# Merging grouped attention, the choice of experts and the sending of rows into one stage, one sequence at a time

## The edit

The stages of grouped attention, choice and sending become one stage, which takes one sequence (eight tiles) at a time: query sequence s against the keys 0 to s, whose K and V stay on the chip. Each engine walks through a fixed list of steps (`what.sequence.key`). Of the 36 q*k products, 15 stay on GpSimd (`Q`) and 21 go to VectorE (`D`), which also sums them; sums of GpSimd's products are `S`. The choice is made for each sequence (`RA`, `PL`, `RB`), with the counts so far carried along, and `SC` sends the rows of one tile. The normalized rows to be sent are kept for 5 sequences instead of 8. The loads of the weights of the last stage (`wm`, `wf`) move from the first stage into the expert stage, since their tile holds K, and a few small tiles, until then; rows of the residual are stored sequence by sequence during the stage. The step lists are cut here except for GpSimd's.

```diff
-        wm, wf = sb("wm", [P, WM_W]), sb("wf", [P, WF_W])
+        wmf = sb("wmf", [P, WM_W + WF_W])
+        wm, wf = wmf[:, 0:WM_W], wmf[:, WM_W:]
...
-                    sp.dma_start(wm[:], wm_in).then_inc(m_wm, 16)
-                    sp.dma_start(wf[:], wf_in).then_inc(m_wf, 16)
...
-        Z2 = sb("Z2", [P, TILES, D], stack=moe_stack)
-        prob = sb("prob", [P, TILES, EXP], stack=moe_stack)
...
+        ZS = 5
+        Z2 = sb("Z2", [P, ZS * GT, D], stack=moe_stack)
+        to_row = sb("to_row", [P, TILES, 2], U32, moe_stack)
+        PAST = float(1 << 20)
...
+            RQ, RV, FT = 3, 3, BANK // P
+            V = pb("V", [P, SEQ, GN])
...
+            Q, qk, qd, av = pb("Q", [P, GN], 2), pb("qk", [P, GN], RQ), pb("qd", [P, GN], 2), pb("av", [P, GN], RV)
+            score, attn = pb("score", [P, SEQ, GT * HEADS]), pb("attn", [P, SEQ, GT * HEADS], 2)
...
+            VECTOR_C = ("X.0 X.1 X.2 X.3 S.0.0 SM.0 SB.0 SS.0 X.4 AT.0 X.5 D.1.1 S.1.0 SM.1 HA.0 SB.1 XF.0 SS.1 D.2.0 AT.1 "
+                        "S.2.1 S.2.2 SM.2 X.6 LM.0 SB.2 RA.0 SS.2 RB.0 HA.1 AT.2 XF.1 D.3.2 S.3.0 S.3.1 S.3.3 SM.3 HA.2 SB.3 "
...
+            GPSIMD_C = ("R1.0 R1.1 R1.2 Q.0.0 R1.3 V.0.0 R1.4 Q.1.0 R2.0 V.1.0 V.1.1 Q.2.1 Q.2.2 R1.5 V.2.0 V.2.1 V.2.2 "
+                        "SC.0.0 Q.3.0 Q.3.1 R2.1 Q.3.3 SC.0.1 SC.0.2 SC.0.3 SC.0.4 R2.2 V.3.0 V.3.1 V.3.2 Q.4.0 Q.4.1 V.3.3 "
+                        "SC.0.5 SC.0.6 SC.0.7 R1.6 SC.1.0 SC.1.1 SC.1.2 SC.1.3 SC.1.4 SC.1.5 SC.1.6 SC.1.7 R1.7 SC.2.0 R2.3 "
+                        "SC.2.1 V.4.0 V.4.1 V.4.2 SC.2.2 V.4.3 Q.6.0 Q.6.1 Q.6.2 V.4.4 V.5.0 V.5.1 V.5.2 V.5.3 V.5.4 SC.2.3 "
+                        "V.5.5 SC.2.4 SC.2.5 SC.2.6 SC.2.7 SC.3.0 SC.3.1 SC.3.2 Q.7.0 Q.7.1 Q.7.2 R2.4 V.6.0 V.6.1 V.6.2 "
+                        "SC.3.3 V.6.3 V.6.4 V.6.5 V.6.6 SC.3.4 SC.3.5 SC.3.6 V.7.0 V.7.1 V.7.2 R2.5 V.7.3 V.7.4 V.7.5 V.7.6 "
+                        "V.7.7 SC.3.7 SC.4.0 SC.4.1 R2.6 SC.4.2 SC.4.3 SC.4.4 SC.4.5 SC.4.6 SC.4.7 R2.7 SC.5.0 SC.5.1 SC.5.2 "
+                        "SC.5.3 SC.5.4 SC.5.5 SC.5.6 SC.5.7 SC.6.0 SC.6.1 SC.6.2 SC.6.3 SC.6.4 SC.6.5 SC.6.6 SC.6.7 SC.7.0 "
+                        "SC.7.1 SC.7.2 SC.7.3 SC.7.4 SC.7.5 SC.7.6 SC.7.7").split()
+            PAIRS = ("T1.0 T1.1 PK.1 PQ.1 PV.1 PQ.2 T2.0 PJ.1 PV.3 T1.4 PQ.4 PQ.5 T2.3 AV.5 TA.5 PJ.5 T2.5 TA.7 T2.7",
...
+                        elif what == "Q":
+                            n = ORDER_Q.index((what, s, k))
+                            g.wait_ge(c_QE, count(SCALAR_C, "QE", s))
+                            g.wait_ge(c_KE, k + 1)
+                            if n >= RQ:
+                                g.wait_ge(c_S, n - RQ + 1)
+                            nc.gpsimd.tensor_tensor(qk[n % RQ][:], Q[s % 2][:], K[:, k, :], ALU.mult).then_inc(c_Q, 1)
+                        elif what == "V":
+                            n = ORDER_V.index((what, s, k))
+                            g.wait_ge(c_EX, s + 1)
+                            g.wait_ge(c_VE, k + 1)
+                            if n >= RV:
+                                g.wait_ge(c_AV, n - RV + 1)
+                            nc.gpsimd.tensor_tensor(by_head(av[n % RV][:]), per_head(attn[s % 2][:, k, :]), by_head(V[:, k, :]),
+                                                    ALU.mult).then_inc(c_V, 1)
+                        elif what == "SC":
+                            t, n = s * GT + k, 2 * s + k // FT
+                            if k == 0:
+                                g.wait_ge(c_RB, s + 1)
+                                g.wait_ge(c_N2, s + 1)
+                            if k % FT == 0 and n >= 4:
+                                g.wait_ge(d_sent[n % 4], 16 * 2 * FT * (n // 4))
+                            for c in range(2):
+                                nc.gpsimd.indirect_dma_start(
+                                    slot_rows, bass.IndirectOffsetOnAxis(ap=to_row[:, t, c:c + 1], axis=0),
+                                    Z2[:, t % (ZS * GT), :], None, bounds_check=SLOTS - 1, oob_is_err=False).then_inc(d_sent[n % 4], 16)
+                    for r in range(4):
+                        g.wait_ge(d_sent[r], 16 * 2 * FT * (2 * SEQ // 4))
...
+                            s_.wait_ge(c_SB, s + 1)
+                            a = attn[s % 2][:, 0:s + 1, :]
+                            nc.scalar.activation(a, a, ACT.Exp, scale=scale).then_inc(c_EX, 1)
...
+                        elif what == "D":
+                            v.wait_ge(c_PQ, s + 1)
+                            if f"QE.{s}" in SCALAR_C:
+                                v.wait_ge(c_QE, count(SCALAR_C, "QE", s))
+                            v.wait_ge(c_KE, k + 1)
+                            n = [x for x in DOTS if x[0] == "D"].index((what, s, k))
+                            own(nc.vector.tensor_tensor(qd[n % 2][:], pair[PAIR_OF[f"PQ.{s}"]], K[:, k, :], ALU.mult))
+                            if LAST_D[s] == (what, s, k):
+                                v.sem_inc(c_free[PAIR_OF[f"PQ.{s}"]], 1)
+                            last = sums(qd[n % 2][:], s, k)
+                            if LAST_DOT[s] == (what, s, k):
+                                own(last)
+                        elif what == "S":
+                            n = ORDER_Q.index(("Q", s, k))
+                            v.wait_ge(c_Q, n + 1)
+                            last = sums(qk[n % RQ][:], s, k)
+                            if LAST_DOT[s] == (what, s, k):
+                                own(last)
+                                v.sem_inc(c_S, 1)
                             else:
-                                own(last)
-                                v.sem_inc(b_prfree, 1)
+                                last.then_inc(c_S, 1)
                         elif what == "SM":
-                            own(nc.vector.tensor_reduce(smax[:], over_keys(score), AX, ALU.max))
+                            own(nc.vector.tensor_reduce(smax[:], over_keys(score, s), AX, ALU.max))
                         elif what == "SB":
-                            own(nc.vector.tensor_tensor(attn[at % 2][:], score, smax[:, None, :, :].to_broadcast([P, GT, GT, HEADS]),
-                                                        ALU.subtract))
-                            v.sem_inc(b_sub, 1)
+                            if s >= 2:
+                                v.wait_ge(c_V, count(GPSIMD_C, "V", s - 2))
+                            own(nc.vector.tensor_tensor(attn[s % 2][:, 0:s + 1, :], score[:, 0:s + 1, :],
+                                                        smax[:, None, :].to_broadcast([P, s + 1, GT * HEADS]), ALU.subtract))
+                            v.sem_inc(c_SB, 1)
...
+                        elif what == "RA":
+                            v.wait_ge(c_LE, s + 1)
                             own(nc.vector.tensor_reduce(lsum[:], lg[:], AX, ALU.add))
                             own(nc.vector.reciprocal(lsum[:], lsum[:]))
+                            own(nc.vector.tensor_tensor(lg[:], lg[:], per_tile(lsum), ALU.mult))
+                            for c in range(2):
+                                top = pk[:, c, s * GT:(s + 1) * GT]
+                                own(nc.vector.tensor_reduce(top, lg[:], AX, ALU.max))
+                                own(nc.vector.tensor_tensor(largest, lg[:], per_tile(top), ALU.is_equal))
+                                own(nc.vector.scalar_tensor_tensor(out=largest, in0=largest, scalar=-float(EXP), in1=iota, op0=ALU.mult, op1=ALU.add))
+                                own(nc.vector.tensor_reduce(first_of[:], largest, AX, ALU.min))
+                                own(nc.vector.tensor_tensor(hot[:, c], numbers[:, None, :].to_broadcast([P, GT, EXP]), per_tile(first_of), ALU.is_equal))
+                                if c == 0:
+                                    own(nc.vector.scalar_tensor_tensor(out=lg[:], in0=hot[:, 0], scalar=-4.0, in1=lg[:], op0=ALU.mult, op1=ALU.add))
+                            if s:
+                                v.wait_ge(c_PL, s)
+                            own(nc.vector.scalar_tensor_tensor(out=marked[:, :, 1:].rearrange("p e t -> p t e"), in0=lg[:], scalar=0.0,
+                                                               in1=hot[:, 1], op0=ALU.is_lt, op1=ALU.add))
+                            own(nc.vector.tensor_tensor_scan(earlier[:].rearrange("p e t -> p (e t)"), run_on[:].rearrange("p e t -> p (e t)"),
+                                                             marked[:].rearrange("p e t -> p (e t)"), 0.0, ALU.mult, ALU.add))
+                            v.sem_inc(c_RA, 1)
+                            own(nc.vector.tensor_copy(marked[:, :, 0:1], earlier[:, :, GT:]))
+                        elif what == "RB":
+                            v.wait_ge(c_PL, s + 1)
+                            at = placed.rearrange("p (e t) -> p e t", t=GT)
```

(142 more changed lines are left out.)

284 lines of the change are left out of this document (88 added, 196 removed), and 12 rows, old and new, of tables (SCALAR_C, TENSOR_C, VECTOR_C).

## The program it belongs to

```python
# hidden_states: (S=8, B=1024, H=128), float32; 16 heads of 8
qkv = jnp.einsum('sbh,oh->sbo', _layernorm(hidden_states), qkv_weight)
scores = jnp.einsum('qbhd,kbhd->bhqk', q, k) * scale          # k, v repeated 4 times
scores = jnp.where(causal, scores, -1e30)                     # causal over the 8 sequences
attn_out = jnp.einsum('bhqk,kbhd->qbhd', softmax(scores), v)
hidden_after_attn = hidden_states + attn_out @ proj_weight.T
ln2 = _layernorm(hidden_after_attn).reshape(-1, H)            # T = 8192 rows
top_p, top_i = jax.lax.top_k(softmax(ln2 @ router_weight.T), 2)
# place of each choice within its expert, counted in the order of the rows
pos = (jnp.cumsum(onehot(top_i), axis=0) * onehot).sum(-1) - 1
keep = pos < cap                                              # cap = 1280
buf[exp_idx, pos_c] += ln2[tok] * keep                        # rows sent to the experts
h2 = gelu(buf @ w1.T) @ w2.T                                  # 16 experts
out = hidden_after_attn + sum over the 2 choices of h2[...] * gate * keep
```

## Where the time went without the edit

| what | before |
|---|---|
| median time | 2467.32 us |
| profiled execution's own time | 2466.33 us |
| its span | 2464.5 us |
| busy share of the span: PE, DVE, ACT, POOL | 71%, 60%, 47%, 64% |
| grouped attention: first VectorE statistics to its last operation | 156.5 to 445.5 us |
| choice of experts on VectorE | 446.0 to 486.5 us |
| row sends on GpSimd | 487.8 to about 651 us |
| expert stage, from its first load | about 655 to 790 us |
| DMA share and granted clock, 655 to 790 us | 0.45, 0.95 |
| busy of VectorE and GpSimd, 200 to 446 us (246 us) | 150.34 us, 177.47 us |
| granted clock, 200 to 446 us | 0.81 |
| VectorE operation on 128x128, such as the subtraction of the largest logit | 0.29 us |

### Profiler output for the unedited kernel

One profiled execution on the slowest core, in us unless ns is written; L12 is line 12 of the kernel. 1 busy time (PEld: TensorE's weight loads), 2 busy tenths in 40 slices (PEclk: granted clock), 3 DMA queues, 4 the chain that ended last, 5 costly groups with the idle time before them and its releaser, 6 DMA issues. The chain is left out here.

```text
span 2464.5 us, 26679 instructions
## 1 busy us (share of the span) xinstructions
PE 1738.2 (71%) x6288; PEld 972.6 (39%) x6288; DVE 1470.6 (60%) x1862; ACT 1165.4 (47%) x1468; POOL 1568.3 (64%) x1055
## 2 busy tenths in 40 slices
PE   7946886100299456538878878888887888887888
PEld 6845664100188322113433333343343343343344
DVE  4646665500011127796896887887886797878820
ACT  1443442000144146516756757757756757655322
POOL 1238885077400237987978978968977976977710
PEclk9967888555599777769999989999999999998989
DMA  2600000021144124656655655765655655666600
GB/s 68 240 21 1 1 1 0 30 96 46 67 164 161 64 88 164 223 189 212 217 196 192 219 200 186 231 197 192 222 192 169 230 200 182 213 221 209 210 14 9
DMA packets 119099, 353.58 MB, mean 143 GB/s; under 512 B 17057, under 2 KB 33881, under 8 KB 118688
## 3 DMA queue, kind: packets, MB, share of 16 engines
q1 hardware_dynamic: 110752, 336.02, 40.4%
q0 software_dynamic: 8192, 15.89, 2.0%
HBM read 309.63 MB, written 43.12 MB: 143 GB/s over the span
## 5 line engine op out<-in xcount | busy, mean ns | idle before, releaser
L1533 POOL TENSOR_TENSOR m_h<-m_h,m_Cs 128x1024 f32<-128x1024 f32 x256 | 606.6, 2375 | 181.3 <-POOLq L1532 158.1
L1308 DVE TENSOR_TENSOR_SCAN m_h<-m_dA,ps 128x1024 f32<-128x1024 f32 x256 | 585.2, 2286 | 90.0 <-DVEq L1305 71.2
L1593 PE MATMUL ps<-m_h,const 128*128 128x512 f32 x512 | 266.9, 651 | 110.4 <-PEq L1591 110.4
L1296 DVE TENSOR_TENSOR ps<-m_Bs,ps 128x1024 f32<-128x1024 f32 x256 | 313.6, 1225 | 49.0 <-DVEq L1292 41.6
L1145 ACT ACTIVATE m_dA<-m_delta,m_rate 128x1024 f32<-128x1024 f32 x256 | 282.3, 1142 | 58.7 <-ACTq L1142 54.6
L1539 POOL TENSOR_TENSOR m_h<-m_h 128x1024 f32<-128x1024 f32 x128 | 302.8, 2366 | 10.0
L1490 POOL DMA_INDIRECT m_got<-slot_outs,m_slots x128 | 124.1, 970 | 228.7 <-POOLq L1488 188.1
L1673 PE MATMUL ps<-m_hb,wf 128*128 128x512 f32 x448 | 216.2, 634 | 45.0 <-PEq L1580 40.9
L810 DVE COPY e_ye<-ps 128x640 f32<-128x640 f32 x32 | 26.4, 825 | 313.8 <-DVEq L809 313.8
L1673 PE MATMUL ps<-m_ha,wf 128*128 128x512 f32 x448 | 202.1, 602 | 9.7 <-PEq L1580 9.5
L1593 PEld LDWEIGHTS ps<-m_h,const 128*128 128x128 f32 x512 | 101.2, 205 | 256.3 <-issue 256.3
(11 more groups left out here) (238 smaller groups left out, 3041.8 us busy)
## 6 DMA issues: line engine op xcount, KB each, us to landing
m_Bs<-bc_rows SPq DMA_DIRECT2D x256, 512.0 KB, 4.9
m_Cs<-bc_rows SPq DMA_DIRECT2D x256, 512.0 KB, 4.2
slot_rows<-zeros SPq DMA_DIRECT2D x20, 512.0 KB, 15.5
e_xe<-slot_rows SPq DMA_DIRECT2D x16, 640.0 KB, 3.9
slot_outs<-e_ye SPq DMA_DIRECT2D x32, 320.0 KB, 2.1
a_x<-x_dram SPq DMA_DIRECT2D x8, 512.0 KB, 4.5
x_res<-X SPq DMA_DIRECT2D x8, 512.0 KB, 5.6
e_we<-moe_dram SPq DMA_DIRECT2D x16, 256.0 KB, 2.7
```

The lines of the kernel that those rows point to most:

```text
L1296: product = nc.vector.tensor_tensor(dBx, Bs[u % RB][:], dxp, ALU.mult)
L1308: nc.vector.tensor_tensor_scan(h[u % 4][:], dA[u % RA][:], dBx, 0.0, ALU.mult, ALU.add)._wait_ge(v_product, 1).then_inc(v_scan, 1)
L1533: product = nc.gpsimd.tensor_tensor(h[u % 4][:], h[u % 4][:], Cs[u % RB][:], ALU.mult)
L1593: mm = nc.tensor.matmul(acc[:, col[c]], ident, h[u % 4][:, col[c]], start=False, stop=n == NS - 1)
```

## Measured

Run time went down by 5.3%.

The changed kernel takes 2338.59 us, the median of 4 runs (2333.19 to 2342.34), against 2467.96 us before: 0.9474 of it, with a 95% interval of 0.9456 to 0.9492. The profiled execution took 2342.34 us, with a span of 2340.5 us.

A forecast was written before the change was run, and what follows sets the result against it. GpSimd's 308 us of work was taken to bound the merged stage; 302 us from its first product at 178.7 us plus 25 us of waits end the sends at 506 us. Sum: 2467 - 147 + 5 = 2325 us, range 2296 to 2362.

The forecast's parts named there:

- GpSimd's sum bounds the merged stage: In the merged attention, choice and send stage, GpSimd's list of 308 us sets the length.
- VectorE is closely behind: In the merged stage, VectorE's operations, with 21 products added, sum to about 270 us, closely behind GpSimd's 308 us.
- size of GpSimd's list: GpSimd's work in the merged stage: products 35 and 71 us, roots 38 us, 128 sends 164 us; 308 us in all.
- time for waits: In the merged stage, 25 us estimated for waits between two nearly full engines and a fixed order.
- 147: Start of the expert stage, at 655 us before: about 147 us go, with sends ending at 506 us and 3 us drain.
- sends cover the last sequence's chain: After the last attn*v product, 33 pairs of sends (84 us) remain to cover the last sequence's chain.
- 5 us for the moved weight loads: Weight loads moved into the expert stage share its queue, where DMA is about half used: 5 us charged.
- slower ending: Merged stage: sequences hardly overlap, eight chains over 512 us against 499 us before; about 2485 us; slower given 0.02.

## Review

### Why the prediction was right, and which terms were mis-sized

**What brought the gain.** The main cause is the overlap: GpSimd's 128 row sends (127.2 us, and 38.1 us of issue between them) ran after attention and the choice of experts before, and now 100 of them start before VectorE has finished these. With the sends moved behind GpSimd's other steps again (and without the wait that keeps rows until they are sent), the kernel took 2437.91 us instead of 2338.59 us. The second part is the move of 21 q*k products from GpSimd to VectorE: with all 36 on GpSimd and the sends overlapped it took 2388.44 us. With both undone it took 2472.36 us against 2467.96 us before, so the merged stage owes its gain to these two: 129.4 us, of which the overlap brings 83.9 to 99.3 us and the move 34.5 to 49.9 us, depending on which of them is there first.

**That GpSimd's sum bounds the merged stage** was right in the main. Giving 21 products back to GpSimd added 48.6 us to its busy time and 49.9 us to the kernel, with its idle time all but unchanged, although VectorE had less to do. But the sum alone is not the stage's length: VectorE's work counts as well, through GpSimd's waits for it (below).

**That VectorE is closely behind** was right for the end of its list: with the sends out of the way it had its last row numbers ready at 473.5 us, only 13.5 us earlier than with them (487.0 us). Its sum was put too high, at about 270 us; it was busy 253.6 us, waits inside its operations included, and the rest of its time went to gaps and handovers.

**The size of GpSimd's list** was put too low, at 308 us. A root of the variance was taken at 2.4 us; with its three small operations and the gaps between them it measures 2.8 us (44.8 us over 16). A send was taken at 1.28 us and measures 1.29 us. With products of 35.0 and 70.6 us the list is 315.7 us.

**The time for waits** is the term that was mis-sized: 25 us were put in. From its first product at 175.3 us to its last send at 523.2 us GpSimd had 348 us for 307 us of that list (three roots lie ahead of it), so about 41 us were waits. The balance is 175.3 + 307.3 + 40.6 = 523.2 us, against 178.7 + 302 + 25 = 505.7 us in the forecast: 3.4 us earlier at the start, 5.3 us more work, 15.6 us more waiting. Smaller terms: from the last send to the first load of the expert stage 4.6 us passed instead of 3, that load came at 656.4 us before and not at 655, and 655 - 505.7 - 3 is 146.3 and not 147. Together these make the 128.6 us that went instead of 147.

**A part of these waits has a cause that the forecast did not name.** VectorE operations that read both inputs from SBUF waited while GpSimd's products ran: a subtraction of about 0.95 us took 6.57 us, ending 0.82 us after GpSimd's run of products. With one input of these operations moved to PSUM, the subtraction took 0.96 us, VectorE's busy time fell by 17.6 us, the expert stage began 8.0 us earlier, and the kernel took 2333.18 us. That is 5.4 us less than the changed kernel, and the two ratios to the kernel before have intervals that overlap. The wait is not as long in every run: with the sends last the same subtractions, both inputs in SBUF and started beside products, too, took 1.04 and 1.26 us, and GpSimd's next product took 3.08 and 3.21 instead of 2.36 us. The Trainium skill, "SBUF — State Buffer", section "SBUF: two separate sides", says that a VectorE operation with two SBUF inputs and a GpSimd operation that reads SBUF contend for one pair of ports, held as an exclusive lock for a whole instruction, with the other blocked. By that rule, the trace agrees on the blocking (6.57 us with two SBUF inputs, 0.96 us with one), and an operation on 128x128 that took 2.09 us ended 0.15 us behind the one product that ran beside it; but the subtraction of 6.57 us waited past several products of 2.0 to 2.4 us in a row, not past one. In the other traces no such operation waited for more than one product. Why the two long subtractions did so here was not tested. The sign of it was there before the change: the scaling of the probabilities had a mean of 665 ns at the size at which its neighbour took 291 ns.

```profile
L567 DVE TENSOR_TENSOR prob<-b_lg,b_lsum 128x128 f32<-128x128 f32 x8 | 5.3, 665 | 1.2
...
L560 DVE TENSOR_TENSOR b_lg<-ps,b_lmax 128x128 f32<-128x128 f32 x8 | 2.3, 291 | 1.2
```

**The rest of the waits, about 33 us,** are handovers in a fixed order: for moments, row numbers, exponentials and, each only 2 us, ScalarE's copies and TensorE's sums. With those operands in PSUM the VectorE operations left with two SBUF inputs waited still (a scan of 128x144 took 2.60 us instead of 0.46 us). No run took these waits away one by one, so how far another order would shorten them stays open.

**That the sends cover the last sequence's chain** was right. After the last attn*v product ended at 429.9 us, GpSimd ran sends and two roots with one pause of more than 1 us (2.66 us, for row numbers).

**The 5 us for the moved weight loads** came close only in sum, to 4.6 us, and by luck: the expert stage is 2.1 us longer (0.8 to 3.6 us in the traces of the four other kernels with these loads). The last stage is 2.5 us longer, but its length varied from 1627.3 to 1634.3 us among the traces of the kernels tried, whose last stages are the same code, so those 2.5 us can't be laid to the change.

**The slower ending,** eight chains that hardly overlap, did not come: the fixed orders kept both engines at 81 to 85% busy from 300 to 450 us, before GpSimd's issue time is counted. In all, 2338.59 us lies 13.6 us above the forecast of 2325 us and within its range of 2296 to 2362 us, and the miss comes from the end of the sends, put 17.5 us too early by the waits and the list; the profiled execution that shows it is itself 3.8 us above the median.

### What to carry to other kernels

A run of indirect DMAs is as much engine work as a run of arithmetic: count its issue time into the list of its engine, and place it where that engine waits for another. Once two engines are nearly full, a forecast by the larger sum needs a wait term: here it was 41 us on 307 us. When VectorE and GpSimd are to run side by side, look for VectorE operations that read two SBUF operands, and put the small one in PSUM: here that took 7.8 us out of GpSimd's waits and 5.4 us off the medians, where the changed kernel's fastest and slowest run are 9.2 us apart.

### What the runs showed of the hardware that was not expected

- A VectorE operation with two SBUF inputs can wait for more than the GpSimd instruction that is running: 6.57 us for 0.95 us of work behind products of 2.0 to 2.4 us in a row, and 6.10 us for 1.09 us in a second place. These two are the exception: in all traces the operations on 128x128 that started while a product ran ended some 0.15 us behind it, after at most 2.33 us instead of 0.30 us.
- The wait goes both ways. With the sends last, a subtraction that started 0.23 us before the end of a product took 1.04 us, and the product after it took 3.08 instead of 2.36 us.
- It is GpSimd's products that are waited for. Beside its row sends the same operations took their usual time: the subtraction of 128x1024 took 1.23 us beside two sends, and the 128x128 operation 0.30 us. The second of these sends took 1.61 us instead of 0.97 us, so a send can be the one that waits.
- The place of the second operand decides it: in the same loop, the longest of eight took 2.09 us with it in SBUF and 0.296 us with it in PSUM.
- Two inputs are not the only case. A copy of 128x16 from SBUF to SBUF took 0.18 us usually and 1.56 us in the two places where a product of GpSimd ran. The 36 reductions of products over 128x1024, with one SBUF input, never waited: all took between 1.208 and 1.222 us.
- GpSimd's indirect DMAs are hardly slowed by a busy VectorE: 994 ns each in the changed kernel, where 100 of 128 start while VectorE works, and 976 ns with VectorE idle.
- A VectorE reduction across keys, so with a step of 128 elements between those it adds or compares, is slower with its input in SBUF: in the kernel before, over 128x1024, it took 1224 ns from PSUM and 1943 ns from SBUF.
